# Block-diagonal attention on 32-column and 32x32 tiles of TensorE instead of the full array and a mask

## The edit

The four 128x128 score matmuls of a head become sixteen, one for each block of 32 tokens: 128 rows by 32 columns of weights, 32 moving columns, each written to the partitions of its block, so that the four tiles' blocks lie side by side in 128 columns of the bank. VectorE copies these 128 columns instead of multiplying 512 columns by the mask. The four value matmuls become sixteen of 32 rows by 32 columns, on the diagonal of the array, with the same 17 moving columns. The mask and its 5 fills on GpSimd go. The features stay as they are.

```diff
-        am = pT[:, 0, 0:2, :]
+        am = pT[:, 0, 0, 0:2 * P].rearrange("p (b s) -> p b s", b=2)
...
-                link(pool.memset(blockmask[:, :], 0.0))
-                for j in range(P // BLK):
-                    link(pool.memset(blockmask[BLK * j:BLK * j + BLK, BLK * j:BLK * j + BLK], 1.0))
...
-            def same_block(n):
+            def copy_blocks(n):
 
                 dve.wait_ge(s_mm, n + 1)
                 if n >= 2:
                     dve.wait_ge(av_mm, n - 1)
-                dve.tensor_tensor(
-                    am[:, n % 2, :].rearrange("p (t q) -> p t q", t=CT),
-                    ps[:, 6, :].rearrange("p (t q) -> p t q", t=CT),
-                    blockmask[:, :].unsqueeze(1).to_broadcast([P, CT, P]), ALU.mult).then_inc(s_ready, 1)
+                dve.tensor_copy(am[:, n % 2, :], ps[:, 6, 0:P]).then_inc(s_ready, 1)
...
                 for i in range(CT):
-                    s_ = slice(P * i, P * i + P)
-                    ins = mm(ps[:, 6, s_], feat[:, n % 2, 1, s_], feat[:, n % 2, 0, s_])
+                    for b in range(P // BLK):
+                        s_ = slice(P * i + BLK * b, P * i + BLK * b + BLK)
+                        ins = mm(ps[BLK * b:BLK * b + BLK, 6, BLK * i:BLK * i + BLK],
+                                 feat[:, n % 2, 1, s_], feat[:, n % 2, 0, s_])
                 ins.then_inc(s_mm, 1)
...
                 for i in range(CT):
                     at = (HD + 1) * (HH * i + h % HH)
-                    ins = mm(ps[:, 1 + 6 * g, at:at + HD + 1], am[:, n % 2, P * i:P * i + P], vone[:, t % 2, i, h, :])
+                    for b in range(P // BLK):
+                        rows = slice(BLK * b, BLK * b + BLK)
+                        ins = mm(ps[rows, 1 + 6 * g, at:at + HD + 1],
+                                 am[rows, n % 2, BLK * i:BLK * i + BLK], vone[rows, t % 2, i, h, :])
                 ins.then_inc(av_mm, 1)
```

More of the change, by code:

```diff
@@ L94, in adaln_two_layers @@
         causal = sb("causal", [P, P], BF16)
-        blockmask = sb("blockmask", [P, P])
         upto = sb("upto", [P, P], BF16)
@@ L1199, in _ @@
                     if t < CH:
-                        same_block(H1 * t + h)
+                        copy_blocks(H1 * t + h)
                         if H1 * t + h + 1 < H1 * CH:
```

## The program it belongs to

```python
qp = elu(einsum('bhcsd,hdf->bhcsf', q, proj)) + 1.0    # c: block of 32 tokens
kp = elu(einsum('bhcsd,hdf->bhcsf', k, proj)) + 1.0
kv = einsum('bhcsf,bhcsd->bhcfd', kp, v)
num = einsum('bhcsf,bhcfd->bhcsd', qp, kv)
z = 1.0 / (einsum('bhcsf,bhcf->bhcs', qp, kp.sum(axis=3)) + 1e-08)
out = num * z[..., None]
```

## Where the time went without the edit

| what | value |
|---|---|
| median of 3 runs | 817.99 us (817.69 to 818.52) |
| the profiled execution's own time | 817.23 us |
| its span | 815.5 us |
| busy, share of the span | TensorE matmul 88%, VectorE 74%, ScalarE 53%, GpSimd 19% |
| chain that ended last, by engine | TensorE 70%, VectorE 19% |
| the mask (line 1081) | x32, 692 ns each (median), from 584.0 to 706.8 us |
| stretch 584 to 616 us | TensorE busy 29.84 of 32.00, VectorE 26.14 |
| stretch 616 to 646 us | TensorE busy 29.85 of 30.00, VectorE 18.74, ScalarE 17.77, granted clock 1.00 |
| stretch 646 to 676 us | TensorE busy 29.86 of 30.00, VectorE 21.89, ScalarE 17.80, granted clock 1.00 |

### Profiler output for the unedited kernel

How to read it: one execution, slowest core, us unless ns; L and a number is a source line. 1 busy time by engine, 2 the same in 40 slices (tenths; PEclk the granted TensorE clock), 3 DMA queues, 4 the chain that set the end, 5 groups by cost and what they waited for, 6 DMA issues and landing times.

```text
span 815.5 us, 12196 instructions
## 1 busy us (share of the span) xinstructions
PE 714.7 (88%) x4454; PEld 352.4 (43%) x4454; DVE 602.0 (74%) x1377; ACT 435.7 (53%) x827; POOL 153.3 (19%) x203
## 2 busy tenths in 40 slices
PE   5689889999999999999999998698899999823990
PEld 3533222333333333333333333356667777622780
DVE  6788999989888998899977662659786676750343
ACT  3502656676767657677677775242456555302530
POOL 7601000001030120001100012201120003353451
PEclk9856999999999999999999999898899999855996
DMA  5678500000700005100000000500000000003006
GB/s 132 172 136 134 137 1 1 2 1 3 114 2 1 1 1 91 27 2 2 1 1 1 1 1 14 220 1 0 1 1 1 1 2 27 14 17 72 25 27 167
DMA packets 30895, 31.66 MB, mean 39 GB/s; under 512 B 3988, under 2 KB 27164, under 8 KB 30564
## 3 DMA queue, kind: packets, MB, share of 16 engines
q1 hardware_dynamic: 28372, 27.76, 15.5%
q0 software_dynamic: 1792, 2.54, 1.0%
q10 hardware_dynamic: 672, 0.59, 0.2%
HBM read 20.64 MB, written 11.12 MB: 39 GB/s over the span
## 4 chain that ended last, share of the span: by engine, by line
PE 70%; DVE 19%; issue 3%; ACT 2%; DMA 2%; POOL 1%; SPq 1%; POOLq 0%; ACTq 0%; DVEq 0%
PE ps L1250 67%; DVE tmax L919 8%; DVE KS L1073 1%; SPq L383 1%; DVE stats L816 1%; DVE nrm L830 1%; POOL slot_in_dram L605 1%; DVE QS L937 1%; PE ps L1341 1%; ACT pT L687 1%; DMA KS<-picked_dram 1%; DVE mv L821 1%; PE ps L1614 1%; PE ps L1333 0%; PE ps L1458 0%
## 5 line engine op out<-in xcount | busy, mean ns | idle before, releaser
L687 ACT ACTIVATE pT<-ps 128x512 f32<-128x512 f32 (+3 forms) x640 | 298.2, 537 | 170.8 <-PE ps L1250 169.0
L919 DVE TENSOR_REDUCE tmax<-ps 128x1 f32<-128x512 f32 (+3 forms) x640 | 349.0, 603 | 53.9 <-PE ps L1250 51.4
L1250 PE MATMUL ps<-KS,QS 96*128 96x512 bf16 (+3 forms) x640 | 227.0, 368 | 13.5 <-DVE tmax L919 9.3
L1250 PE MATMUL ps<-QS,KS 104*128 104x512 bf16 (+3 forms) x640 | 220.9, 352 | 3.4 <-ACT pT L687 1.6
L1250 PE MATMUL ps<-pT,Vg 128*32 128x512 f32 (+3 forms) x1280 | 150.7, 543 | 0.3 <-ACT pT L687 0.2
L1250 PEld LDWEIGHTS ps<-KS,QS 96*128 96x128 bf16 x640 | 63.2, 99 | 163.9 <-DVE tmax L919 132.3
L583 POOL TENSOR_SCALAR_AFFINE_SELECT pT<-pT 128x512 f32<-128x512 f32 x64 | 40.7, 636 | 405.3 <-ACT pT L687 405.3
L1250 PEld LDWEIGHTS ps<-QS,KS 104*128 104x128 bf16 x640 | 62.3, 98 | 71.4 <-ACT pT L687 31.7
L758 ACT ACTIVATE KS<-ps 128x1024 f32<-128x1024 f32 x32 | 32.8, 1024 | 51.3 <-PE ps L1250 51.3
L1250 PE MATMUL ps<-hT,pfold 128*128 128x512 f32 x128 | 60.1, 592 | 0.0
L1250 PE MATMUL ps<-causal,identb 128*128 128x128 bf16 x256 | 59.5, 233 | 0.0
(11 more groups left out here) (200 smaller groups left out, 672.9 us busy)
## 6 DMA issues: line engine op xcount, KB each, us to landing
QS<-in_L_ffn_w_dram SPq DMA_DIRECT2D x2, 2048.0 KB, 10.2
KS<-qk_parts_dram SPq DMA_DIRECT2D x9, 384.0 KB
qk_parts_dram<-shared SPq DMA_DIRECT2D x24, 128.0 KB, 2.5
picked_dram<-zeros SPq DMA_DIRECT2D x1, 2048.0 KB, 18.6
KS<-picked_dram SPq DMA_DIRECT2D x8, 256.0 KB, 5.0
QS<-qk_parts_dram SPq DMA_DIRECT2D x6, 256.0 KB
slot_in_dram<-zeros SPq DMA_DIRECT2D x1, 1320.0 KB, 13.2
QS<-qk_parts_dram SPq DMA_DIRECT2D x3, 384.0 KB
```

The costliest lines, as they stand in the source:

```text
L687: act.activation(pT[:, u % 3, j, off:CW], ps[:, n % 3, off:CW], ACT.Exp, scale=SCALE)\
L919: dve.tensor_reduce(tmax[:, it % 2, HG * qi + j, kc:kc + 1], ps[:, 3 + a % 3, 0:w], AX.X, ALU.max).then_inc(a_maxed, 1)
L1250: return pe.matmul(o, lhsT, rhs, start=start, stop=stop, skip_group_check=True)
```

## Measured

New time over old: 0.977, so faster.

The kernel after takes 799.53 us (median of 4 runs, 798.43 to 800.12) against 817.84 us before (4 runs): 18.3 us less, a ratio of 0.977 with a 95% interval of 0.976 to 0.978. The profiled execution took 800.11 us, span 798.4 us. It came to the first feature of the second attention 2.5 us later than the profile before (584.08 instead of 581.57 us); in the profiles of this study that moment lies anywhere between these two, and the change alters nothing on TensorE, VectorE or ScalarE ahead of it. So the stage is measured from there to the residual of its last chunk: 581.57 to 714.69 us before, 584.08 to 697.85 us after, 133.1 against 113.8 us. The rest behind it is equal within 0.3 us.

What follows compares the result with a forecast made beforehand. TensorE was taken to bound the second attention from about 604 to 707 us. 21 us over 26 heads, plus 2 us for the copy, less 5 us for VectorE's stretches, made 18 us: 800 us, 80% range 787 to 817.

Steps and rivals of the forecast that it cites:

- TensorE sets the pace, by its weight loads: Second attention, about 604 to 707 us: TensorE leads; 128-column weight loads set scores (0.90 us) and values (0.82 us) a head.
- Passes on different tiles start close together: Score and value groups: four passes on different column strips start within about 40 ns; eight rounds at some 30 ns, 0.25 us.
- Switching, about 0.2 us a group: Scores and values: switching in and out adds about 0.2 us, making a group 0.45 us; saving 0.82 us a head.
- Row tiles one after another, the way to slower: Values' tiles write one bank serially, 1.4 us for 0.82; with slower scores, 0.4 us a head lost, 828 us; chance 0.18.
- The copy, worth 2 us in the first heads: VectorE's copy, a quarter of the mask's elements, saves some 0.4 us a head, worth 2 us in first heads VectorE leads.
- 5 us given back to VectorE's stretches: VectorE's residual and normalising stretches will show, as TensorE has less work to cover them: 5 us taken off the gain.

## Review

### Why the prediction was right

The forecast was 800 us (787 to 817) and faster; 799.53 us was measured, 18.3 us less. The main cause is TensorE's shorter score and value groups: with both on small tiles and VectorE's copy kept as long as the old mask, the kernel still gained 13.5 us (804.11 us). The short copy adds the other 4.6 us, part of which goes with a higher clock (below). The sum said 18 us; in the profiles the second attention itself gained 19.3 us, the whole kernel 18.3 us. Two terms were off in opposite directions, and the total owes part of its closeness to that.

- **TensorE sets the pace, by its weight loads.** Right on the pace. The score and value groups of a head fell from 0.90 and 0.82 us to 0.39 and 0.37 us with four times as many passes, and a chunk of 8 heads from 32.3 to 26.8 us. That the weight loads are the reason is argued, not shown by itself: on the full array a pass starts every 0.10 to 0.12 us whether 17 or 128 columns stream, but the small tiles changed the width of the loads and the overlap of the passes at once.
- **Passes on different tiles start close together.** Right: eight rounds at some 30 ns, 0.25 us, were forecast from the first attention; the 32 passes of the scores started within 0.26 us, in fours, one four every 0.03 us.
- **Switching, about 0.2 us a group.** Too small, and this is the step that missed. A group and its switches were to take 0.45 us. They take 0.39 and 0.37 us by themselves, and over a chunk the untouched groups grew by 2.5 us: features by 1.6 us (0.2 us a head, 0.1 us for each neighbour on small tiles: with only the scores, or only the values, on small tiles they took 1.82 us instead of 1.72), and the groups between heads by 0.9 us, about 0.2 us of it waiting. So the two groups of a head cost about 1.04 us with their switches, not 0.90, and TensorE gains 0.71 us a head (5.45 us in 8, and 0.2 us of added waits), not 0.82: over 26 heads 2.9 us less than forecast. The Trainium skill, TensorEngine Tiling (Array Packing), Key Properties, says that a change of tiling mode drains the engine. For changes to and from the full array the trace agrees, with about 0.1 us at an edge; between the 32x32 and the 128x32 tiles it shows no cost, as the values take 0.37 us whichever follows.
- **Row tiles one after another, the way to slower.** It did not happen: the 32 value passes on the diagonal, with four row groups writing one bank, took 0.37 us, no longer than the scores, which use all rows. The Trainium skill, in Gotcha 1 of the same page, says that different row tiles can't access one bank at the same time; on the diagonal, where each row group has partitions of its own in the bank, this run shows no cost of it, and the measurement decides.
- **The copy, worth 2 us in the first heads.** That place was right: from the first feature to the scores of the sixth head took 20.0 us instead of 22.2, and the shorter operation alone, behind full-width TensorE groups, gave 2.7 us. On top of small tiles it was worth 4.6 us, which the prediction did not count. With the copy kept long TensorE waited 2.0 us more for VectorE's features (7.2 against 5.2 us); but about 2.2 of the 5.5 us between the two profiles lie where the granted clock was 0.50 with the long copy and higher without it (as from 604.4 to 607.7 us). Whether the long copy brings that lower clock about, or it fell by chance, is open.
- **5 us given back to VectorE's stretches.** Too much. From the scores of the sixth head to the last residual TensorE was busy 20.3 us less and idle 3.1 us more, so that this part fell by 17.2 us (110.9 us down to 93.7). Of the 3.1 us only 0.2 us fall on each full chunk, 0.8 us before the first residual and 1.8 us on the last chunk, whose interval fell by 2.4 us against 5.5 in a full one. Behind a residual, VectorE's path up to the next scores even became shorter, 3.6 us instead of 4.0 (649.69 to 653.29, and 658.69 to 662.69 before). The last chunk also met the lower clock earlier than before: its router logits took 1.41 us instead of 0.89. With the copy kept long it took 1.3 us more (22.5 against 21.2 us), about 0.6 us of it for the clock.

### What to carry to other kernels

Where a group of matmuls has blocks of 32 inside 128x128 and takes the same time however few columns it streams, try small tiles: 32-column tiles make the weight loads a quarter as wide and let passes of four strips run together, here 0.9 us down to 0.4 with four times the passes. Count the switches: each edge between full array and small tiles cost about 0.1 us, and the neighbours pay it. Judge a cheaper copy behind the engine that leads by what is left once that engine is faster: here it was worth 2.7 us before and 4.6 us after, the clock's part included. And look at the granted clock, stretch by stretch, before reading the gain of a single run: with the scores alone on small tiles a lower clock hid, by an estimate from its rows, some 3.6 us of about 9.

### What the runs showed of the hardware

- Matmul passes on small tiles started about every 8 ns, loads included (32 passes: 0.46 us from first start to last end, 199 ns each).
- The cost of a switch lies in the full-array neighbours. Where scores on the full array stand ahead of them, the features' first weight load starts 0.11 us ahead of its pass (643.09 and 643.20); behind scores on small tiles load and pass start together (626.91), and the group is 0.1 us longer. In the same way the first load of the values came 0.42 us ahead of its pass on the full array (644.49 and 644.91), and together with it on small tiles (628.83), the loads sitting idle for 0.76 us against the usual 0.24. From 32x32 tiles to 128x32 tiles no extra time is seen: the values take 0.37 us whether scores or a full-array group follow.
- In two of the six profiles the granted clock fell to 0.50, the lower of its two levels, for some 3 us behind the scores of the sixth head (with the scores alone on small tiles, and with the long copy). TensorE had just waited 1.4 and 1.7 us; with the whole change it waited 1.7 us in the same place and the clock stayed at 1.00, so the wait alone does not explain it. Scores and features that took 2.39 us at the full clock took 3.96 us there.
